# Attention over image columns: x cast two pairs at a time, bias and relu spread over three engines, bias row made later

## What was changed

ScalarE normalises and casts two pairs in one instruction each: xn in odd steps, x_hi in even steps; GpSimd takes x_lo of one pair from the double tile as before, and xn runs up to three pairs ahead. In 9 steps of a sample (not the last) ScalarE applies bfc and relu to u in place at the head of its step, and VectorE only adds to x; in 7 steps TensorE adds bfc; in the other 16 VectorE takes two instructions. VectorE measures two pieces in 14 steps and one in 4. At the start VectorE makes the bias row after the statistics of the first sample, not before. TensorE's and GpSimd's loops go by four steps, and ScalarE's steps of a sample are all written out.

```diff
-LEAD = 2
+LEAD = 3
-MEASURED = [1] + [2] * 13 + [1] * 5
-FULL = [MEASURE + n for n, pieces in enumerate(MEASURED) if pieces == 2]
+MEASURED = [2] * 14 + [1] * 4
+FULL = [7, 9, 11, 13, 15, 17, 19]
+SCALAR = [6, 8, 10, 12, 14, 16, 18, 26, 29]
...
-        xn = [sb(f"xn{n}", [C, H, PAIR]) for n in range(2)]
-        x_hi = [sb(f"x_hi{n}", [C, H, PAIR], F16) for n in range(2)]
+        xn = [sb(f"xn{n}", [C, 2, H, PAIR]) for n in range(2)]
+        x_hi = [sb(f"x_hi{n}", [C, 2, H, PAIR], F16) for n in range(2)]
...
 (ScalarE)
-            def step(i, par, buf, p, s):
-                if live(i + 2):
...
-                    wait(act, x_lo_done, i + 1)
-                    nc.scalar.activation(xn[par][:, :, :], Xhw[xb][:, :, bass.ds(col, PAIR)], ACT.Identity,
-                                         bias=shift[xb][:, :], scale=rstd[xb][:, :]).then_inc(xn_done, 1)
+            def step(i, at, buf, p, s, relu=False):
+                par, nxt = at % 2, 1 - at % 2
+                if relu:
+                    wait(act, u_in_psum, i - 2)
+                    nc.scalar.activation(u_ps[:, :], u_ps[:, :], ACT.Relu, bias=b_raw[:, 3:4]).then_inc(scalar_relu_done, 1)
                 if live(i - 1):
                     high_half(i - 1, nxt, 1)
-                if live(i + 2):
-                    wait(act, xn_done, i + 3)
-                    wait(act, q_in_psum, i + 1)
-                    nc.scalar.activation(x_hi[par][:, :, :], xn[par][:, :, :], ACT.Copy).then_inc(x_hi_done, 1)
+                if par and live(i + 3):
...
+                    wait(act, x_lo_done, i + 1)
+                    nc.scalar.activation(xn[n][:, :, :, :].rearrange("c r h w -> c h r w"),
+                                         Xhw[xb][:, :, col:col + 2 * PAIR].rearrange("c h (r w) -> c h r w", w=PAIR),
+                                         ACT.Identity, bias=shift[xb][:, :], scale=rstd[xb][:, :]).then_inc(xn_done, 2)
+                if not par and live(i + 2):
+                    n = (at + 2) // 2 % 2
+                    wait(act, xn_done, i + 4)
+                    wait(act, q_in_psum, i)
+                    nc.scalar.activation(x_hi[n][:, :, :, :], xn[n][:, :, :, :], ACT.Copy).then_inc(x_hi_done, 2)
...
 (GpSimd)
-                if isinstance(p, int) and p == 29 and not (isinstance(s, int) and s == B - 1):
+                if isinstance(p, int) and p == 28 and not (isinstance(s, int) and s == B - 1):
                     normaliser(s + 1, 1 - buf)
...
+                    wait(pool, x_hi_done, i + 3 + (1 - par))
+                    wait(pool, q_in_psum, i + 1)
+                    nc.gpsimd.tensor_tensor(x_lo[par][:, :, :], xn[n][:, par, :, :], x_hi[n][:, par, :, :],
                                             ALU.subtract).then_inc(x_lo_done, 1)
...
 (VectorE)
-                    if isinstance(p, int) and p in FULL and loads is not None:
+                    if isinstance(p, int) and p in SCALAR and loads is not None:
+                        wait(dve, scalar_relu_done, s * len(SCALAR) + SCALAR.index(p) + 1)
+                        nc.vector.tensor_tensor(place, place, u_hw, ALU.add).then_inc(y_done, 1)
+                    elif isinstance(p, int) and p in FULL and loads is not None:
                         nc.vector.scalar_tensor_tensor(place, u_hw, 0.0, place, ALU.max, ALU.add).then_inc(y_done, 1)
...
             nc.vector.memset(minus_half[:, :], -0.5).then_inc(half_done, 1)
+            for chunk in range(CHUNKS):
+                dve.wait_ge(loaded[0][chunk], 16)
+                for n in range(chunk * PER_CHUNK, (chunk + 1) * PER_CHUNK):
+                    last = measure(0, n)
+            last.then_inc(pieces_done, 1)
+            for part in statistics:
+                part(0, 0)
             dve.wait_ge(row_in, 2 * 16)
             nc.vector.tensor_copy(b_hi[:, :], b_row[:, :]).then_inc(bias_done, 1)
...
-            for chunk in range(CHUNKS):
-                dve.wait_ge(loaded[0][chunk], 16)
-                for n in range(chunk * PER_CHUNK, (chunk + 1) * PER_CHUNK):
-                    last = measure(0, n)
-            last.then_inc(pieces_done, 1)
-            for part in statistics:
-                part(0, 0)
             samples(dve, step, sample, N + 2)
```

More of the change, by code:

```diff
@@ L142, in build @@
         u_in_psum, relu_done, y_done = sem("u_in_psum"), sem("relu_done"), sem("y_done")
+        scalar_relu_done = sem("scalar_relu_done")
         pieces_done = sem("pieces_done")
@@ L163, in samples @@
             for i in range(-LEAD, 0):
-                step(i, i % 2, 0, i, 0)
+                step(i, i % 4, 0, i, 0)
             sample(0, 0, 1)
@@ L170, in samples @@
             for i in range(N, last + 1):
-                step(i, i % 2, 0, i - N, B)
+                step(i, i % 4, 0, i - N, B)
         block = ctx.enter_context(nc.Block())
@@ L200, in hold, with step @@
                 sp.sem_inc(turn, 1)
-            def step(i, par, buf, p, s):
-                nxt = 1 - par
+            def step(i, at, buf, p, s):
+                nxt = 1 - at % 2
                 if live(i - 1):
@@ L240, in product, with qkv_passes, step @@
                 return last
[L242 to L247, removed]
+            def qkv_passes(m, at):
+                hi, lo = x_hi[at // 2][:, at % 2, :, :], x_lo[at % 2][:, :, :]
+                return [(wT_hi[:, m, :], hi), (wT_lo[:, m, :], hi), (wT_hi[:, m, :], lo)]
+            def step(i, at, biased):
+                par, nxt, after = at % 2, 1 - at % 2, (at + 1) % 4
                 if live(i):
@@ L261, in step @@
                     wait(pe, v32_done, i + 1)
-                    product(v_hw, qkv_passes(2, nxt)).then_inc(v_in_psum, 1)
+                    product(v_hw, qkv_passes(2, after)).then_inc(v_in_psum, 1)
                     wait(pe, k32_done, i + 1)
-                    product(k_hw, qkv_passes(1, nxt)).then_inc(k_in_psum, 1)
+                    product(k_hw, qkv_passes(1, after)).then_inc(k_in_psum, 1)
                     wait(pe, q32_done, i + 1)
-                    product(q_hw, qkv_passes(0, nxt)).then_inc(q_in_psum, 1)
+                    product(q_hw, qkv_passes(0, after)).then_inc(q_in_psum, 1)
                 if live(i - 1):
@@ L299, in sample, with static, loop @@
                 base = s * PAIRS
-                for p in range(2):
-                    step(base + p, p % 2, False)
+                def static(lo, hi, biased=()):
+                    for p in range(lo, hi):
+                        step(base + p, p % 4, p in biased)
+                def loop(lo, hi, biased=()):
+                    with pe.Fori(lo, hi, 4) as p:
+                        for n in range(4):
+                            step(base + p + n, (lo + n) % 4, n in biased)
+                static(0, 4)
                 if loads is None:
-                    stretches = [(2, PAIRS - 4, False)]
-                else:
[L306 to L319, removed]
+                    loop(4, PAIRS - 4)
+                    static(PAIRS - 4, PAIRS)
+                else:
+                    static(4, 6)
+                    loop(6, 18, (0, 2))
+                    static(18, 20, (18,))
+                    loop(20, PAIRS)
+            samples(pe, lambda i, at, buf, p, s: step(i, at, False), sample, N + 1)
         @block.scalar
@@ L327, in high_half @@
                 nc.scalar.activation(p16[par][:, 0, w, :, :], probs[par][w][:, :, :], ACT.Copy).then_inc(p_hi_done, 1)
-            def step(i, par, buf, p, s):
-                nxt = 1 - par
-                if live(i + 2):
[L332 to L335, removed]
+            def step(i, at, buf, p, s, relu=False):
[3 more added lines that the diff above has]
+                    nc.scalar.activation(u_ps[:, :], u_ps[:, :], ACT.Relu, bias=b_raw[:, 3:4]).then_inc(scalar_relu_done, 1)
+                if live(i - 1):
+                    high_half(i - 1, nxt, 1)
+                if par and live(i + 3):
+                    ahead = p + 3 >= PAIRS
+                    col = (p + 3 - PAIRS if ahead else p + 3) * PAIR
+                    xb, n = 1 - buf if ahead else buf, (at + 3) // 2 % 2
+                    if p + 3 in (0, PAIRS):
@@ L336, in step @@
                         wait(act, shift_done, s + 2 if ahead else 1)
                     wait(act, x_lo_done, i + 1)
-                    nc.scalar.activation(xn[par][:, :, :], Xhw[xb][:, :, bass.ds(col, PAIR)], ACT.Identity,
-                                         bias=shift[xb][:, :], scale=rstd[xb][:, :]).then_inc(xn_done, 1)
-                if live(i - 1):
-                    high_half(i - 1, nxt, 1)
-                if live(i + 2):
-                    wait(act, xn_done, i + 3)
-                    wait(act, q_in_psum, i + 1)
-                    nc.scalar.activation(x_hi[par][:, :, :], xn[par][:, :, :], ACT.Copy).then_inc(x_hi_done, 1)
+                    nc.scalar.activation(xn[n][:, :, :, :].rearrange("c r h w -> c h r w"),
```

(24 more changed lines are left out.)

## The computation

```python
xn = group_norm(x, groups=32, eps=1e-5)
q, k, v = (relu(einsum('oc,bchw->bohw', wm, xn) + bm) for wm, bm in ((wq, bq), (wk, bk), (wv, bv)))
attn = softmax(q^T k / sqrt(C))          # for each sample and column: 256 x 256
o = attn @ v
x = x + relu(einsum('oc,bchw->bohw', wfc, o) + bfc)
```

## Where the time went without the edit

| | busy us | share of the span | instructions |
|---|---|---|---|
| TensorE (PE) | 3056.7 | 97% | 19338 |
| VectorE (DVE) | 2733.0 | 87% | 5157 |
| ScalarE (ACT) | 2809.6 | 90% | 7172 |
| GpSimd (POOL) | 2782.2 | 89% | 2599 |

### Its profile

The page is one execution under the profiler, slowest core; times in us unless marked ns, Lnnn a source line. Parts: engine busy times, 40 slices in busy tenths (PEclk is TensorE's granted clock), DMA queues, the critical chain, the costliest instruction groups (busy, mean ns, idle before and its releaser), DMA issues.

```text
span 3137.0 us, 75033 instructions
## 1 busy us (share of the span) xinstructions
PE 3056.7 (97%) x19338; PEld 2327.5 (74%) x19338; DVE 2733.0 (87%) x5157; ACT 2809.6 (90%) x7172; POOL 2782.2 (89%) x2599
## 2 busy tenths in 40 slices
PE   4999999999999999999999999999999999999996
PEld 2777777777777777777777777777777777777774
DVE  5898888889888898888989889898898988889885
ACT  4999999999999999999999999999999999999995
POOL 4899898999989999898998999999899898998995
PEclk9999999999999999999999999999999999999998
DMA  7449869497694967949588595876949769496666
GB/s 245 87 89 205 188 129 257 91 223 166 152 240 89 243 147 171 218 95 261 121 192 202 110 260 107 211 177 136 254 92 229 162 152 237 87 252 137 139 148 168
DMA packets 1156402, 538.82 MB, mean 172 GB/s; under 512 B 1090178, under 2 KB 1090692, under 8 KB 1156228
## 3 DMA queue, kind: packets, MB, share of 16 engines
q1 hardware_dynamic: 1155072, 537.03, 74.2%
q10 hardware_dynamic: 1156, 0.27, 0.0%
HBM read 134.48 MB, written 134.22 MB: 86 GB/s over the span
## 4 chain that ended last, share of the span: by engine, by line
PE 92%; DVE 2%; issue 2%; POOL 2%; ACT 1%; DMA 0%; ACTq 0%; POOLq 0%; DVEq 0%; SPq 0%
PE s_ps L255 27%; PE u_ps L239 22%; PE fv_ps L273 14%; PE v_ps L239 10%; PE q_ps L239 10%; PE k_ps L239 10%; POOL p L407 1%; DVE pieces L453 1%; POOL probs_w L424 1%; ACT probs_w L352 0%; POOL x_lo L419 0%; DVE u_ps L522 0%; DMA b_row<-in_L_conv_bfc 0%; DVE negmax_w L512 0%; DVE x_sample L525 0%
## 5 line engine op out<-in xcount | busy, mean ns | idle before, releaser
L407 POOL TENSOR_TENSOR p<-probs_w,p 128x512 f16<-128x512 f32 x1024 | 1172.5, 1158 | 136.1 <-ACT p L327 135.8
L424 POOL TENSOR_TENSOR probs_w<-probs_w,rsum_w 128x512 f32<-128x512 f32 x1024 | 1043.4, 1040 | 126.3 <-DVE rsum_w L497 122.6
L352 ACT ACTIVATE probs_w<-s_ps,negmax_w 128x256 f32<-128x256 f32 x2048 | 940.4, 471 | 103.1 <-DVE negmax_w L512 78.0
L255 PE MATMUL s_ps<-k,q 128*128 128x256 f32 x4096 | 969.2, 379 | 1.6 <-ACT q L358 1.6
L512 DVE TENSOR_REDUCE negmax_w<-s_ps 128x2 f32<-128x512 f32 x1024 | 704.8, 691 | 285.5 <-PE s_ps L255 264.9
L255 PEld LDWEIGHTS s_ps<-k,q 128*128 128x128 f32 x4096 | 738.3, 190 | 88.0 <-ACT q L358 3.0
L239 PE MATMUL u_ps<-pT,fv_hi 128*128 128x256 f16 x4096 | 776.8, 273 | 12.3 <-DVE x_sample L525 7.1
L327 ACT ACTIVATE p<-probs_w 128x512 f16<-128x512 f32 x1024 | 636.2, 621 | 27.0 <-POOL probs_w L424 24.2
L419 POOL TENSOR_TENSOR x_lo<-xn,x_hi 128x512 f16<-128x512 f32 x512 | 593.9, 1160 | 6.8 <-ACT x_hi L345 6.8
L273 PEld LDWEIGHTS fv_ps<-wT,v 128*128 128x128 f32 x4096 | 537.7, 192 | 73.4
L239 PE MATMUL u_ps<-pT,fv_lo 128*128 128x256 f16 x2048 | 558.8, 273 | 0.0
(11 more groups left out here) (59 smaller groups left out, 3397.3 us busy)
## 6 DMA issues: line engine op xcount, KB each, us to landing
x_sample<-in_x SPq DMA_DIRECT2D x256, 512.0 KB, 4.9
out_x<-x_sample SPq DMA_DIRECT2D x256, 512.0 KB, 3.3
pT<-p SPq DMA_TRANSPOSE x1024, 3.2
w_raw<-in_L_conv_wq ACTq DMA_DIRECT2D x1, 64.0 KB, 4.4
w_raw<-in_L_conv_wk ACTq DMA_DIRECT2D x1, 64.0 KB, 5.6
w_raw<-in_L_conv_wv ACTq DMA_DIRECT2D x1, 64.0 KB, 6.6
w_raw<-in_L_conv_wfc ACTq DMA_DIRECT2D x1, 64.0 KB, 7.7
b_row<-in_L_conv_bfc ACTq DMA_DIRECT2D x2, 0.5 KB
```

The lines of the kernel that those rows point to most:

```text
L255: last = nc.tensor.matmul(s_ps[w][:, a * H:(a + 1) * H], q32[:, w, a * 128:(a + 1) * 128], k32[:, w, :], start=True, stop=True)
L352: last = nc.scalar.activation(probs[par][w][:, a, :], s_ps[w][:, a * H:(a + 1) * H], ACT.Exp, bias=negmax[w][:, a:a + 1], accum_out=sums[w ...
L407: nc.gpsimd.tensor_tensor(p16[par][:, 1, w, :, :], probs[par][w][:, :, :], p16[par][:, 0, w, :, :], ALU.subtract).then_inc(p_lo_done, 1)
L424: nc.gpsimd.tensor_tensor(probs[par][w][:, :, :], probs[par][w][:, :, :], rsum[w][:, :].rearrange("p (a o) -> p a o", o=1).to_broadcast([1 ...
```

## Timing with the edit

Run time stayed within half a per cent, down by 0.33%.

The changed kernel took 3127.80 us, the median of 9 executions (3126.57 to 3130.96), beside 3138.16 us of the kernel before (3136.36 to 3140.04); the ratio is 0.9967 with a 95% interval of 0.9958 to 0.9976. It is faster by 10.4 us, somewhat over a third of what was forecast. Its profiled execution took 3126.57 us, with a span of 3124.8 us beside 3137.0 us.

What follows compares the result with a forecast made beforehand. The prediction took TensorE to set the pace, its chain 92% PE and PE busy 97% of the span. From 3136.5 us it took 19.8 and 10.3 and added 2 for waits: 3108 us, range 3099 to 3122 us.

Steps and rivals of the forecast that it cites:

- TensorE sets the pace, and 90 steps that no longer have bias matmuls save 19.8 us in the launch: On TensorE's chain: 90 steps, six in each of 15 samples, lose two bias matmuls, 0.22 us each, 19.8 us together.
- The earlier statistics save 10.3 us: At the start: first-sample statistics made before the bias row end near 24.6 us, not 35.9 us; 10.3 us are left.
- the 1 us allowed for the longer first xn and x_hi: At the start: the first xn and x_hi cover two pairs, taking about 1 us off the 11.3 us gain.
- ScalarE's load stays about the same: On ScalarE: 135 relus add 93 us, fusing xn and x_hi pairs returns an estimated 60 to 110 us.
- Two microseconds for new waits of TensorE: In the steps: ScalarE's bursts can make exp and GpSimd late by half a microsecond; 2 us allowed for TensorE waits.
- bursts of ScalarE: On ScalarE: a step with relu and double x_hi is long, the next short, which can push exp and GpSimd late.
- The way to the other side, half of the relus' time on the chain: In relu steps: ScalarE waits for u, half of 93 us lands on the chain, about 3153 us; slower given 0.04.

## Afterwards

### Why the prediction was wrong: the two gains came, and 17 us were lost where the loop and the sample change

The forecast was 3108 us, 28 us less than before; measured were 3127.8 us, 10.4 us less. Its two gains were 19.8 and 10.3 us, and it allowed 2 us for new waits of TensorE. The main cause of the shortfall is that TensorE's outer loop had grown too long: its jump back stopped TensorE in 6 places, and 9.1 us were lost there; another 8.0 us were lost in two steps of each sample.

- **TensorE sets the pace, and 90 steps that no longer have bias matmuls save 19.8 us in the launch: right.** Steps with a bias product take 6.09 us, steps without take 5.87 us in both kernels, and the traces show 19.7 us less.
- **The earlier statistics save 10.3 us: right in kind, too large by 2.5 us.** The first product of x came at 35.75 us, not 43.50 us, which is 7.8 us. The statistics ended at 27.1 us, not at the forecast 24.6 us: VectorE began the last two of its 32 pieces at about 25.8 us, when their data had landed, and needed 1.3 us more. The average rate of the loads had been turned into an end that was too early; the 1 us allowed for the longer first xn and x_hi was right. The late bias row alone, in the kernel before, gave 7.6 us (3130.27 us, ratio 0.9974).
- **ScalarE's load stays about the same: right.** Its busy time went from 2809.6 to 2801.5 us. The relus cost 89.1 us, and the pairs saved 133 us (738.8 to 605.6 us), beyond the 60 to 110 us of the forecast.
- **Two microseconds for new waits of TensorE: the step that failed.** The traces show 17.1 us, in two places.
  - *The jump of TensorE's outer loop, 9.1 us: not foreseen, and the largest cause of the shortfall.* The change writes out four steps in each of TensorE's loops, so that the body of the outer loop, over two samples, holds 32 steps and not 20. The branch back, which took 0.21 us in TensorE's queue, takes 3.30 to 3.62 us, and the scores behind it wait 14.1 us in 6 times, where TensorE had waited 7.1 us for VectorE. The instructions are fetched again: one queue of instruction transfers carried 91 packets, not 12. With a body of 16 steps, and the same sequence of matmuls, the branch took 0.21 us again, that queue carried 14 packets and the kernel took 3117.20 us (ratio 0.9938). With the body of the kernel before written out to 32 steps and nothing else changed, the branch took 4.05 to 4.28 us, the queue carried 90 packets and the kernel took 3161.93 us, 23 us more than before; of this, by an estimate, 14 us came from TensorE's lower clock behind the stops. ScalarE's written-out steps are not the cause, as they stayed in the first of these and were absent from the second.
  - *Steps 29 and 30 of the 32 of a sample, 8.0 us: the kind of loss was foreseen, its size and place were not.* The forecast had bursts of ScalarE making exp and GpSimd late, at a price of 2 us, and saw them in all steps with a relu. The bursts cost nothing in the even steps. They cost 0.5 us a sample in the one place where GpSimd is already late, because it waits 1.08 us for the next sample's statistics. The kernel before had this wait too, and its steps took 5.87 us there: it is the wait and ScalarE's longer work together. With the relu of step 29 moved to step 22, step 29 fell only from 6.29 to 6.13 us; with the statistics two steps earlier as well, GpSimd's wait was gone and both steps went to 5.87 us. Whether the rest of ScalarE's part is the double xn or its new place in the step, no run shows.
- **The way to the other side, half of the relus' time on the chain: did not occur.** ScalarE's relu waited 22.6 us for u in all. Apart from step 29, the steps with a relu are no longer than their bias products make them: 6.09 us in steps 6 to 18, where TensorE has bias products too, and 5.87 us in step 26.

The kernel is faster because the bias matmuls and the wait at the start, 27.5 us together, were on the path that sets the end. It is faster by no more than 10.4 us because the jump and steps 29 and 30 took 17.1 us back. With TensorE's body at 16 steps, the relu moved and the statistics earlier, the kernel took 3111.21 us (ratio 0.9912, 0.9896 to 0.9929), 3 us above the forecast.

On the branch: the Trainium skill, in "Runtime: NRT & Kernel Launch", section "Instruction fetch mechanics", gives TensorE an instruction memory of 2048 instructions and says that "A taken branch whose target isn't in the current 2-page window forces a DMA fetch of the target page before execution can continue". The traces agree in direction: they hold some 80 records of TensorE in a step, so by an estimate bodies of 16 and 20 steps are about 1,300 and 1,650 and jump in 0.21 us, and one of 32 steps is about 2,600 and jumps in 3.3 to 4.3 us. The Trainium skill has blocks of 256 instructions in the same section; two of them would not hold the bodies of 16 and 20 steps, and these jump without a stop, so a window of two such blocks is not borne out for TensorE here. No run here shows where between 20 and 32 steps the limit lies.

### What to carry to other kernels

When a change writes out more steps in a loop of the engine that sets the pace, look at the outermost jump as well: measure the branch itself and the idle time marked "issue" behind it, and keep the body small or let that engine's loop go by fewer steps. The count of instruction packets in the list of DMA queues tells whether the body is fetched again. A reserve that holds on average is to be checked in the one step of a period in which other engines already come late, here the step in which the next sample's normaliser is made. Where data arrive in chunks, an earlier start ends when the last chunk has landed plus the work on that chunk, not when the mean rate says.

### What the runs showed of the hardware that was not expected

- A jump of TensorE went from 0.21 us to between 3.3 and 4.3 us when the body of its loop grew from 20 to 32 steps; TensorE's array stood still for 2.2 to 3.1 us each time. The queue of instruction transfers carried 12 and 14 packets with bodies of 20 and 16 steps, 91 and 90 with 32.
- After a stop of 3.04 us the granted clock was 0.52 in the next 3 us, and the scores took 3.75 us in place of 1.89 us. In the changed kernel the stops are shorter, and in the profiled execution one of the six, of 2.49 us, was followed by such a stretch, while another of the same length was not. Its row has the stretch, its length, PE busy, granted clock, DMA share and GB/s:

```profile
993.00:997.00 4.00, 3.17 (x11) 0.78 0.26 52
```

- A double xn of 1024 elements takes 1323 ns where two of 512 took 828 ns each, and a double x_hi takes 1043 ns where two took 615 ns each.
